# A graph-attention kernel: logit sums brought up to the gathers, head rows' products in float32, h's parts kept in DRAM

## What was changed

- Start: h's rows are transposed before their ReLU, as soon as each block of 128 rows is normalised; the ReLU is taken when the transposed banks are split. The first product waits for half of the splits. The row-wise high and low parts of h are made in chunks 0 and 1, stored to DRAM, and loaded into the gather slots after the last edge.
- The counts of the adjacency matrix are summed in chunks 6 and 7 in hrow's place, and no longer in chunks 13 and 14 in the gather slots.
- All logit sums are placed in chunks 6 to 13; chunk 12 takes 14 and chunk 13 takes eight.
- Chunks 12 and 13 are now the two W_on halves. The W_hn products of the head rows follow them: 16 plain float32 matmuls on weights as they were loaded, with the head block of h joined again from its parts.
- The partial products stay in SBUF (stage and topsum) and no longer go through DRAM.
- The split of the adjacency into parts is placed before that of z's banks.

```diff
-        adj = sb("adj", [P, NM, N], F32, over="gath")
+        adj = sb("adj", [P, NM, N], F32, over="hrow")
+        hrow_l = sb("hrow_l", [P, NM, D], F32R, over="gath")
         hrow_h = sb("hrow_h", [P, NM, D], F32R, over="gath", shift=4 * NM * D)
+        hT = sb("hT", [P, KT, P], F32, over="wa_b")
...
-                for r, order in ((0, ((on, 0), (hn, 0), (hn, 1), (on, 1))), (D, ((hn, 0), (hn, 1), (on, 0), (on, 1))))]
+                for r, order in ((0, ((on, 0), (on, 1))), (D, ((hn, 0), (hn, 1), (on, 0), (on, 1))))]
...
+            for m in range(NM):
+                pool.wait_ge(s_hr_h, m + 1)
+                pool.dma_start(h_hi[m * P:(m + 1) * P, :], hrow_h[:, m, :]).then_inc(s_hst, 16)
+                pool.wait_ge(s_hr_l, m + 1)
+                pool.dma_start(h_lo[m * P:(m + 1) * P, :], hrow_l[:, m, :]).then_inc(s_hst, 16)
             pool.wait_ge(s_idxok, 1)
+            pool.wait_ge(s_hst, 2 * 16 * NM)
...
+            pool.wait_ge(s_edge, ET + GB)
+            for m in range(NM):
+                pool.dma_start(hrow_h[:, m, :], h_hi[m * P:(m + 1) * P, :]).then_inc(s_hld[m], 16)
+                pool.dma_start(hrow_l[:, m, :], h_lo[m * P:(m + 1) * P, :]).then_inc(s_hld[m], 16)
...
-        SUM_AT |= {(12, k): 42 + k for k in range(8)}
-        SUM_AT |= {(13, k): 50 + k for k in range(2)}
-        SUM_AT |= {(13, 4 + k): 52 + k for k in range(4)}
-        SUM_AT |= {(14, k): 56 + k for k in range(6)}
-        SUM_AT |= {(15, k): 62 + k for k in range(2)}
+        SUM_AT |= {(12, 0): (42, 43), (12, 1): (44, 45), (12, 2): (46, 47), (12, 3): (48, 49), (12, 4): (50, 51),
+                   (12, 6): (52, 53), (12, 7): (54, 55)}
+        SUM_AT |= {(13, 0): (56,), (13, 1): (57, 58), (13, 2): (59,), (13, 3): (60, 61), (13, 5): (62, 63)}
...
-        ADJ_AT = {(13, 1): ((0, 0), (0, 1)), (14, 0): ((1, 0),), (14, 1): ((1, 1),), (14, 2): ((2, 0),), (14, 3): ((2, 1),)}
+        EDGE_AT |= {divmod(84 + i, KT): 42 + i for i in range(22)}
+        ADJ_AT = {(6, 1): (0, 0), (6, 3): (0, 1), (6, 5): (1, 0), (6, 7): (1, 1), (7, 2): (2, 0), (7, 5): (2, 1)}
...
-            for m in range(NM):
-                act.wait_ge(s_norm, m + 1)
-                nc.scalar.activation(hrow[:, m, :], hrow[:, m, :], ACT.Relu).then_inc(s_h, 1)
+            def h_high(k):
+
+                act.wait_ge(s_tp, k + 1)
+                nc.scalar.activation(actT_h[:, k, :], ps[:, h_bank(k), :], ACT.Relu).then_inc(s_th, 1)
...
+            def keep_second_halves():
+
+                chunk_done(act, CH_EDGE + 1)
+                act.wait_ge(s_ohu, OS + 2 * ET)
+                for m in range(1, NM):
+                    nc.scalar.copy(topsum[:, m, FB:D], ps[:, NM + m, :]).then_inc(s_copied, 1)
...
-            for q in range(CH_EDGE + 4):
+            for q in range(CH_EDGE + 2):
                 edge_chunk(q)
-            q = CH_EDGE + 4
+            q = CH_EDGE + 2
+            keep_second_halves()
             act.wait_ge(s_degin, 1)
             nc.scalar.activation(rs_root[:, :], rs_in[:, :], ACT.Ln).then_inc(s_dseed, 1)
...
+            pe.wait_ge(s_ht, 1)
+            pe.wait_ge(s_degin, 1)
+            for n in range(NN):
+                if n:
+                    pe.wait_ge(s_copied, base + 4)
+                for k in range(KT):
+                    pe.wait_ge(s_raw[k], (CH_EDGE + 2 + n) * 16 + 16)
+                    nc.tensor.matmul(ps[:, NM + n, :], hT[:, k, :], raw[:, k, :], start=(k == 0), stop=(k == KT - 1)).then_inc(s_hn, 1)
...
+                        dve.wait_ge(s_edge, ET + GB)
+                        nc.vector.tensor_tensor(hT[:, :, :], f32(actT_h[:, :, 0:P]), f32(actT_l[:, :, 0:P]), ALU.add).then_inc(s_ht, 1)
```

More of the change, by code:

```diff
@@ L155, in gnn_kernel @@
         s_st = [sem(f"stage_stored{i}") for i in range(4)]
-        s_topl = [sem(f"top_loaded{m}") for m in range(NM)]
+        s_hst = sem("h_parts_stored")
+        s_hld = [sem(f"h_parts_loaded{m}") for m in range(NM)]
+        s_ht = sem("head_rows_joined")
+        s_hn = sem("head_weights_used")
+        s_hnc = sem("head_banks_done")
         s_mask = sem("masks_ready")
@@ L226, in gnn_kernel, with h_bank @@
         ADDED = {q: sum(1 for p in range(q + 1) if p not in PLAIN and USE[p, 0] % GB == USE[q, 0] % GB) for q in range(ET)}
+        def h_bank(k):
+            return (NM + k) % KT
         TP_H = KT
@@ L247, in _, with load_behind_head @@
             q = CH_EDGE
-            for w, row, n in [c[:3] for c in NODE[0] + NODE[1]] + [(W1t, 0, n) for n in range(NN)]:
+            for c in NODE[0]:
                 for k in range(KT):
-                    load(w, row, n, q, k)
+                    load(c[0], c[1], c[2], q, k)
+                q += 1
+            def load_behind_head(w, row, n, used, k):
+                sp.wait_ge(s_hn, used * KT + k + 1)
+                sp.dma_start(raw[:, k, :], w[row + k * P:row + (k + 1) * P, n * FB:(n + 1) * FB]).then_inc(s_raw[k], 16)
+            for k in range(KT):
+                load(W_hn, 0, 0, q, k)
+            for k in range(KT):
+                load_behind_head(W_hn, 0, 1, 0, k)
+            for c, (w, row, n, _) in enumerate(NODE[1]):
+                for k in range(KT):
+                    if c == 0:
+                        load_behind_head(w, row, n, 1, k)
+                    else:
+                        load(w, row, n, q, k)
+                q += 1
+            for n in range(NN):
+                for k in range(KT):
+                    load(W1t, 0, n, q, k)
                 q += 1
@@ L350, in _ @@
                 gather_add(q, 3)
+            pool.wait_ge(s_edge, ET + GB)
+            for m in range(NM):
+                pool.dma_start(hrow_h[:, m, :], h_hi[m * P:(m + 1) * P, :]).then_inc(s_hld[m], 16)
+                pool.dma_start(hrow_l[:, m, :], h_lo[m * P:(m + 1) * P, :]).then_inc(s_hld[m], 16)
             pool.wait_ge(s_ohu, OS + 2 * ET)
-            for i in range(4):
-                pool.wait_ge(s_st[i], 16 * (CH_EDGE + 2))
             bias(0, b_hn)
             bias(1, b_on)
-            pool.wait_ge(s_hr_l, NM)
+            pool.wait_ge(s_deg, 2)
+            pool.wait_ge(s_adjs, 2)
             for m in range(NM):
                 pool.dma_start(hrow[:, m, :], x[m * P:(m + 1) * P, :]).then_inc(s_xr[m], 16)
[L360 to L365, removed]
+            pool.wait_ge(s_top, 7)
             bias(0, b1)
@@ L394, in gnn_kernel @@
-        ADJ_AT = {(13, 1): ((0, 0), (0, 1)), (14, 0): ((1, 0),), (14, 1): ((1, 1),), (14, 2): ((2, 0),), (14, 3): ((2, 1),)}
[L395 to L401, removed]
+        SUM_AT = {(6 + i, k): (i * TC + k,) for i in range(6) for k in range(TC)}
@@ new lines, in gnn_kernel @@
+        SUM_AT |= {(12, 0): (42, 43), (12, 1): (44, 45), (12, 2): (46, 47), (12, 3): (48, 49), (12, 4): (50, 51),
+                   (12, 6): (52, 53), (12, 7): (54, 55)}
+        SUM_AT |= {(13, 0): (56,), (13, 1): (57, 58), (13, 2): (59,), (13, 3): (60, 61), (13, 5): (62, 63)}
+        assert [q for at_ in sorted(SUM_AT) for q in SUM_AT[at_]] == list(range(ET))
+        EARLIER = 12
+        EDGE_AT = {divmod(48 + i // TC * KT + i % TC - EARLIER, KT): i for i in range(42)}
+        EDGE_AT |= {divmod(84 + i, KT): 42 + i for i in range(22)}
@@ new lines, in gnn_kernel @@
+        EDGE_AT = {at_: EDGE_AT[at_] for at_ in sorted(EDGE_AT)}
+        assert list(EDGE_AT.values()) == list(range(ET))
+        ADJ_AT = {(6, 1): (0, 0), (6, 3): (0, 1), (6, 5): (1, 0), (6, 7): (1, 1), (7, 2): (2, 0), (7, 5): (2, 1)}
+        ONEHOT_AT = {divmod(c * KT + k - 1, KT): qs for (c, k), qs in SUM_AT.items() if c < 13 or k < 5}
+        ONEHOT_AT |= {(12, 4): (52, 53), (13, 3): (62, 63)}
+        del ONEHOT_AT[12, 5]
+        assert [q for at_ in sorted(ONEHOT_AT) for q in ONEHOT_AT[at_]] == list(range(ET))
@@ L403, in gnn_kernel @@
+        SPLIT_AT = {(5 + i, KT - 1): (i * TC, i * TC + TC) for i in range(6)}
+        SPLIT_AT |= {(11, 7): (42, 52), (12, 4): (52, 56), (12, 6): (56, 59), (13, 1): (59, 62), (13, 3): (62, 64)}
         SLOT, SLOT_FREE, user = {}, {}, {s: ET - OS + s for s in range(OS)}
[L404 to L407, removed]
+        for q in range(ET):
+            SLOT[q] = q % TC % OS if q < 6 * TC else (q - 6 * TC) % OS
+            SLOT_FREE[q] = OS + user[SLOT[q]] + 1
+            user[SLOT[q]] = ET + q
@@ L439, in high @@
                 nc.scalar.copy(dst, ps[:, b, :]).then_inc(s_th, 1)
-            for k in range(KT):
-                high(actT_h[:, k, :], k, k + 1)
+            def h_high(k):
+                act.wait_ge(s_tp, k + 1)
+                nc.scalar.activation(actT_h[:, k, :], ps[:, h_bank(k), :], ACT.Relu).then_inc(s_th, 1)
             def round_w(q, k):
-                act.wait_ge(s_raw[k % RAW], (q * (KT // RAW) + k // RAW) * 16 + 16)
+                act.wait_ge(s_raw[k], (q if q < CH_EDGE + 2 else q + 2) * 16 + 16)
                 act.wait_ge(s_slot, q * KT + k + 1)
@@ L473, in store_b, with keep_first_halves, keep_head_rows @@
```

(130 more changed lines are left out.)

52 lines of the change are left out of this document (14 added, 38 removed).

## What the kernel has to compute

```python
h = relu(layernorm(x))
feat = concat([h[src], h[dst]], axis=1)
e = relu(feat[kind] @ W_kind + b_kind)        # three kinds of edges: hh 256, oo 1280, ho 6656
logit = (e @ W_a + b_a)[:, 0]
m = segment_max(logit, dst);  ex = exp(logit - m[dst])
den = segment_sum(ex, dst);   alpha = ex / den[dst]
z = segment_sum(alpha[:, None] * h[src], dst)
nf2 = concat([h, z], axis=1)
x = x + concat([relu(nf2[:128] @ W_hn + b_hn), relu(nf2[128:] @ W_on + b_on)])
h = relu(layernorm(x))
deg = 1 + count(src)                          # self loops added
out = x + segment_sum(deg[src]**-0.5 * deg[dst]**-0.5 * (h @ W.T + b)[dst], src)   # with self loops
```

## The kernel as it stood

| what | value |
|---|---|
| time, median of 3 (lowest, highest) | 643.06 us (639.37, 648.28) |
| profiled execution: time, span in the trace | 643.92 us, 641.8 us |
| TensorE matmul busy | 564.2 us (88%) |
| VectorE busy | 458.1 us (71%) |
| ScalarE busy | 309.3 us (48%) |
| GpSimd busy | 176.1 us (27%) |
| chain that ended last | PE 46%, VectorE 21%, DMA 18%, ScalarE 7% |
| DMA moved | 140.52 MB, mean 219 GB/s |

### Profiler output for the unedited kernel

One profiled execution on the slowest core, in us unless ns is written; L12 is line 12 of the kernel. 1 busy time (PEld: TensorE's weight loads), 2 busy tenths in 40 slices (PEclk: granted clock), 3 DMA queues, 4 the chain that ended last, 5 costly groups with the idle time before them and its releaser, 6 DMA issues.

```text
span 641.8 us, 8249 instructions
## 1 busy us (share of the span) xinstructions
PE 564.2 (88%) x2372; PEld 416.1 (65%) x2377; DVE 458.1 (71%) x975; ACT 309.3 (48%) x491; POOL 176.1 (27%) x165
## 2 busy tenths in 40 slices
PE   0799999999879997998988996657797999989997
PEld 0688777777546775765666664423577777868885
DVE  6716147678795887999999696768685449888452
ACT  2613312113159997648474565659673346324210
POOL 2000110075453665465655535500002000000000
PEclk9899999999898999899999998868987899999999
DMA  8335364389999999999999999944233537602111
GB/s 325 117 120 190 106 226 139 130 225 380 331 295 335 286 327 345 291 332 358 348 339 310 327 326 306 306 103 136 81 118 133 214 108 267 214 0 66 65 74 59
DMA packets 55975, 140.52 MB, mean 219 GB/s; under 512 B 6275, under 2 KB 6403, under 8 KB 55939
## 3 DMA queue, kind: packets, MB, share of 16 engines
q0 software_dynamic: 20624, 74.98, 38.1%
q1 hardware_dynamic: 27072, 50.34, 23.0%
q10 hardware_dynamic: 8242, 14.75, 6.2%
HBM read 123.27 MB, written 16.78 MB: 218 GB/s over the span
## 4 chain that ended last, share of the span: by engine, by line
PE 46%; DVE 21%; DMA 18%; ACT 7%; issue 5%; POOL 2%; ACTq 1%; DVEq 0%; POOLq 0%
PE ps L668 29%; DMA gath<-tab_b,tabl_i 12%; PE ps L618 4%; DVE gath L946 4%; PE ps L798 4%; PE ps L851 3%; ACT onehot L494 3%; DVE ring_l L921 3%; DMA gath<-tab_a,tabl_i 3%; PE ps L829 3%; DVE gath L941 2%; PE ps L757 2%; DMA raw<-in_L_gnn_W_on_dram 1%; DVE onehot L963 1%; ACT ring_h L447 1%
## 5 line engine op out<-in xcount | busy, mean ns | idle before, releaser
L668 PE MATMUL ps<-ring_h,actT_h 128*128 128x512 f32 x520 | 229.5, 441 | 9.8 <-DVE ring_l L921 5.3
L668 PE MATMUL ps<-ring_h,actT_l 128*128 128x512 f32 x520 | 208.6, 401 | 0.0
L668 PE MATMUL ps<-ring_l,actT_h 128*128 128x512 f32 x520 | 208.2, 400 | 0.0
L494 ACT ACTIVATE onehot<-onehot,lgs 128x512 bf16<-128x512 bf16 x192 | 124.6, 712 | 67.3 <-DVE onehot L963 65.0
L447 ACT CAST ring_h<-raw 128x512 fp32r<-128x512 f32 x176 | 103.8, 614 | 94.6 <-PE ps L668 72.7
L921 DVE TENSOR_TENSOR ring_l<-raw,ring_h 128x512 fp32r<-128x512 f32 x176 | 117.7, 685 | 36.3 <-ACT ring_h L447 36.2
L668 PEld LDWEIGHTS ps<-ring_h,actT_h 128*128 128x128 f32 x520 | 101.3, 195 | 45.5 <-DVE ring_l L921 6.9
L668 PEld LDWEIGHTS ps<-ring_h,actT_l 128*128 128x128 f32 x520 | 100.8, 194 | 23.0
L618 PE MATMUL ps<-onehot 128*128 128x512 bf16 x290 | 84.1, 399 | 35.1 <-ACT onehot L494 30.5
L668 PEld LDWEIGHTS ps<-ring_l,actT_h 128*128 128x128 f32 x520 | 101.4, 195 | 20.4
L301 POOL DMA_INDIRECT gath<-tab_a,tabl_i x64 | 71.8, 1122 | 149.5 <-DVE gath L946 69.4
(11 more groups left out here) (172 smaller groups left out, 508.8 us busy)
## 6 DMA issues: line engine op xcount, KB each, us to landing
raw<-in_L_gnn_W_ho_dram SPq DMA_DIRECT2D x32, 256.0 KB, 4.0
raw<-in_L_gnn_W_oo_dram SPq DMA_DIRECT2D x32, 256.0 KB, 4.9
raw<-in_L_gnn_W_hh_dram SPq DMA_DIRECT2D x32, 256.0 KB, 7.1
raw<-in_L_gnn_W_on_dram SPq DMA_DIRECT2D x32, 256.0 KB, 4.8
raw<-in_L_gnn_W_hn_dram SPq DMA_DIRECT2D x32, 256.0 KB, 4.1
tab_a<-stage ACTq DMA_DIRECT2D x24, 256.0 KB, 7.6
tab_b<-stage ACTq DMA_DIRECT2D x24, 256.0 KB, 7.0
raw<-in_L_gnn_W_dram SPq DMA_DIRECT2D x16, 256.0 KB, 3.2
```

Source lines behind the costliest of these rows:

```text
L494: ins = nc.scalar.mul(onehot[:, s, 1 + i, :], onehot[:, s, 1, :], lgs[:, i, q:q + 1])
L668: mm = nc.tensor.matmul(ps[:, first + m, :], w, v, start=(k == 0 and i == 0), stop=(k == KT - 1 and i == 2))
```

## A guess before measuring

The kernel waits for the last gathers, then for ScalarE's scaling of one-hots, with sums closing 49 us after the last landing. Gains 25 - 4 + 5 + 1 = 27 us gave 616 us, range 602 to 631.

## Timing with the edit

Faster: a run takes 3.1% less time than it did.

The changed kernel took 621.18 us in the median of four runs (617.56 to 623.89), the kernel before 642.63 us on the same chip. The ratio is 0.969, with a 95% interval of 0.964 to 0.973: 21.5 us less. The profiled execution took 621.47 us, with a span of 619.7 us.

A forecast was written before the change was run, and what follows sets the result against it.

The forecast's parts named there:

- The sums would close some 20 us behind the last landing: Behind the last gathers: sums trail by four steps, about eight tiles at 2.1 us of ScalarE plus rounding, closing near 443.
- The earlier start, 5 us: At the start: ReLU leaves the path (3.90 us) and products begin after half of the splits; 5 us carry through the gathers.
- VectorE in the crowded chunk might give back 4 us: Late chunk with 14 tiles of one-hots and the edges together: VectorE may give back 4 us of the gain.
- Three steps of nine matmuls take 7 us: TensorE behind the last sum: three steps of nine matmuls are left, 7 us at 0.227 us each.
- the head product takes 14 us: Head product in float32: 16 matmuls of 512 columns at 0.9 us each, 14 us against 11 us for the 48 replaced.
- The exponentials wait for the end of chunk 13, three copies and two tables: Before the softmax: ScalarE copies three banks after the last step and loads its tables, so the first exponential comes near 454.
- z starts 21 us after them: From the exponentials to z: softmax 15 us more, adjacency columns and transposes 6, so z starts near 475, a gain of 25.
- Storing and reading back h's parts: Stored before the first gather, read back after the last: costs 14 us if neither hides; the strongest way to the other side.
- Splitting the adjacency during z: During the z product: splitting the adjacency there is worth 1 to 2 us.

## Looking back

### Why the prediction was right, with one step wrong

The forecast was 616 us in a range of 602 to 631, by a sum of 27 us of gain; measured were 621.18 us and 21.5 us. The main cause of the outcome is the one the forecast built on. The kernel waited for the logit sums behind the last gather, and the change leaves less for ScalarE and VectorE to do between the last edge and the softmax: the sums close 22.5 us behind the start of the last edge's reduction, where it was 49.2. In that stretch ScalarE's busy time fell from 40.1 to 16.5 us: by some 10 us with 21 scalings of one-hots and not 36, by 8.6 with four roundings of weights and not 19, by 3.9 with the rounding of h's rows made earlier.

Two undoings say what parts of this are worth. With the head rows' products put back into three passes, but the sums left early, the kernel took 633.9 us, 12.7 us more, and from the last edge to the end 12.0 us more in the trace. With four tiles' sums put back by one chunk (on the change with an earlier store, 612.3 us) it took 622.2 us, 9.9 us more. But the trace of that run is 4.6 us longer, and lost this ahead of the last edge (5.6 us), where VectorE waited to read out sums that were not yet closed; behind it nothing was lost. How the 26.7 us divide between the places of the sums and the work that was taken out of the stretch is therefore not shown, and no run puts back the sums of the adjacency matrix or the copies that went through DRAM.

- *The sums would close some 20 us behind the last landing, near 443 us.* The distance was right: 22.5 us from the last edge. The time was 449.2, because the last edge came at 426.7 us and not at 422.6.
- *The earlier start, 5 us, would carry through the gathers, and VectorE in the crowded chunk might give back 4 us.* This is the step that failed: together 1 us to the good, and the last edge came 4.1 us later. The first product started 4.0 us earlier, tile 0 was reduced 5.2 us earlier and tile 58 still 8.4 us earlier, but tile 60 came 4.2 us later. ScalarE issues the last table chunk's stores in its own program order, behind the scalings of two tiles a step and not one, which also wait for VectorE's one-hots, so they went out 4.3 us later (390.1 against 385.8 us); the last of them needed 11.5 us to land among the gathers, and GpSimd issued no gather for 12.5 us meanwhile. With those stores issued at 381.0 us, and nothing else changed, the gap shrank to 2.1 us, the last edge came 9.5 us earlier and the kernel took 612.34 us: 8.8 us less. The forecast looked at where the sums gain, and not at what else stands in the same program order as the sums. That its total still came within 5 us is in part luck: the 4 us set aside for VectorE stand against part of a loss that it did not foresee. VectorE's own late step, the reading of four banks between tiles 58 and 59, is still there in the run with the early stores and costs the last edge nothing that shows.
- *The lead of the start is worth something in itself.* Yes, but no run measures it alone. With ReLU first again the kernel took 627.63 us, 6.5 us more, and that run's chunk 0 ended 10.1 us later than the change's, where the kernel before was 5.5 us later. By that proportion the lead of the change is worth 3.5 us, as an estimate; in the run with the early stores the last edge came 5.4 us ahead of the kernel before.
- *Three steps of nine matmuls take 7 us behind the last sum; the head product takes 14 us.* Measured 6.18 us and 14.4 us (455.2 to 469.7 us). The forecast's own 0.227 us for each of 27 gives 6.1 us.
- *The exponentials wait for the end of chunk 13, three copies and two tables, near 454, and z starts 21 us after them.* They started at 459.9, 10.7 us behind the close of the sums where 11 were forecast, and z 19.5 us after them. The copies and tables take 4.5 us (455.4 to 459.9), and put all of TensorE's chunk 13 in front of the softmax, though the sums had closed 6.2 us before. In the kernel before the exponentials came 3.2 us behind the close and z 25.3 us after them; so this part grew by 1.8 us and gave nothing.
- *Storing and reading back h's parts could cost 14 us each way.* Neither shows. The first gather was issued at 70.88 us, 5.5 us earlier than in the kernel before, and its releaser is a table store and not a store of h. The loads, issued from 428.3 to 432.1 us, took 7.8 and 9.3 us in the median (high and low parts), and z needs them at 479.5.
- *Splitting the adjacency during z gives 1 to 2 us.* The part from z's start to the end took 1.2 us less; no run isolated it.

In the two traces the span fell by 22.1 us: 26.7 between the last edge and the close of the sums and 1.2 behind z's start, against 1.8 more up to z and a last edge that came 4.1 us later. By the run with the early stores these 4.1 are a lead of 5.4 us less 9.5 us for the stores.

### What to carry to other kernels

When work is moved into a stretch of an engine that runs in program order, list everything else that this engine issues there, DMA stores above all, and ask who waits for each. Here one issue of stores placed a step earlier was worth 8.8 us, 40% of the whole change. And behind a serial stage such as a softmax, put work that only the otherwise idle engine needs: a product that takes TensorE 14.4 us and not 11 (48 matmuls of 0.227 us, an estimate), but leaves ScalarE and VectorE alone, brought 12.7 us.

### What the hardware showed

- A float32 matmul of 512 columns is recorded as two instructions, and 16 of them took 14.4 us, 0.90 us each, against 0.227 us for one in float32r, the form of the passes on high and low parts: 4.0 times. By the Trainium skill, FP8 and Floating Point Precision (TensorE Precision Notes), true FP32 makes four passes through the array; the ratio of 4.0 in the trace agrees with that. Three passes on parts (0.68 us) are thus cheaper on TensorE, and were dearer for the kernel, by 12.7 us.
- Each of ScalarE's two table loads ahead of the softmax took 1.28 us. By the Trainium skill, ScalarE: Activation LUTs (What ACT_TABLE_LOAD costs), a load is about 1283 ns, with about 1380 ns of drain on top. The trace agrees on the first; of the second it shows nothing here, as load, square-root step, load and step fill 457.0 to 459.9 us, with at most 20 ns between pieces.
- TensorE's granted clock was lower in the kernel before where the sums were waited for. In the windows 424 to 432 and 432 to 440 us it had TensorE busy for 3.54 and 6.53 us at a granted clock of 0.56 and 0.59, close to the lower of its two levels (1.2 of 2.4 GHz); the changed kernel had it busy for 6.87 and 6.59 us:

```profile
424.00:432.00 8.00, 6.87 (x24) 4.25 (x22) 7.25 (x22) 6.05 (x12) 3.74 (x7) 0.86 0.54 165
432.00:440.00 8.00, 6.59 (x29) 4.24 (x30) 4.29 (x15) 8.00 (x14) 0.67 (x2) 1.00 1.06 361
```

The columns are the window, its length, busy time and count of PE, PEld, DVE, ACT and POOL, then the granted clock, the DMA share and GB/s. The clock stood at 0.86 and 1.00 there. It does not go by the busy time of the same window alone: from 440 to 448 us the kernel before had TensorE busy for 4.66 us at 1.00. The low clock has a price in rows: the 32 matmuls of adjacency columns behind the softmax took 6.62 us before, after a wait of 3.3 us and at 0.50 throughout, and 5.16 us after, at 1.00 until 474 us and 0.50 to 0.52 from there; the 32 earlier ones in the kernel before (from 457.97 us) took 3.48 us at 1.00.
